# Bias rows of the weights by DMA and a VectorE subtraction, in place of TensorE folding, in a mixture-of-experts block

**Trace summary.** One profiled execution on the slowest core, in us unless ns is written; L12 is line 12 of the kernel. 1 busy time (PEld: TensorE's weight loads), 2 busy tenths in 40 slices (PEclk: granted clock), 3 DMA queues, 4 the chain that ended last, 5 costly groups with the idle time before them and its releaser, 6 DMA issues.

```text
span 629.9 us, 12118 instructions
## 1 busy us (share of the span) xinstructions
PE 517.9 (82%) x3146; PEld 423.7 (67%) x3146; DVE 405.1 (64%) x1455; ACT 311.4 (49%) x734; POOL 303.2 (48%) x365
## 2 busy tenths in 40 slices
PE   5596759999988898879788978987888999998960
PEld 4333538888877777767677767776767787776750
DVE  7764355566546798576754679865766556666656
ACT  4235325655545566545344546754644555555520
POOL 5788077500007882345620488414555027777740
PEclk9999999999988999998888999988989999999995
DMA  8722213322324221012223332101123332222407
GB/s 273 221 61 86 49 52 108 93 59 60 96 69 99 73 62 27 27 49 73 82 74 99 82 86 63 35 19 51 52 70 87 103 82 72 73 77 74 114 27 200
DMA packets 71751, 51.31 MB, mean 81 GB/s; under 512 B 10191, under 2 KB 65398, under 8 KB 71690
## 3 DMA queue, kind: packets, MB, share of 16 engines
q1 hardware_dynamic: 63274, 33.50, 20.2%
q0 software_dynamic: 8416, 17.06, 9.2%
HBM read 25.95 MB, written 25.03 MB: 81 GB/s over the span
## 4 chain that ended last, share of the span: by engine, by line
PE 48%; DVE 20%; issue 10%; DMA 7%; ACT 6%; POOL 6%; SPq 3%; DVEq 0%; POOLq 0%; ACTq 0%
PE bank L776 7%; PE bank L766 7%; PE bank L777 6%; PE bank L758 4%; DVE X L1156 4%; PE bank L760 3%; PE bank L759 3%; DMA y_units<-expert_rows,result_i 3%; POOL y_units L454 3%; PE bank L697 3%; POOL expert_rows_by_token L462 2%; PE bank L666 2%; PE bank L751 2%; DMA slot_rows<-fill 2%; DVE hl L1126 2%
## 5 line engine op out<-in xcount | busy, mean ns | idle before, releaser
L1126 DVE TENSOR_TENSOR hl<-bank,hh 128x512 fp32r<-128x512 f32 x156 | 107.7, 690 | 122.8 <-ACT hh L559 119.2
L776 PE MATMUL bank<-W2p,hh 128*128 x624 | 170.6, 306 | 3.6 <-DVE yt L1136 3.1
L405 POOL DMA_INDIRECT slot_rows<-XN,slot_i x128 | 128.5, 1004 | 74.3 <-DVE slot_i L970 38.0
L777 PE MATMUL bank<-W2p,hl 128*128 x624 | 157.5, 285 | 0.0
L454 POOL DMA_INDIRECT y_units<-expert_rows,result_i x96 | 93.2, 971 | 128.7 <-DMA expert_rows<-yt 69.4
L776 PEld LDWEIGHTS bank<-W2p,hh 128*128 128x128 f32 x624 | 121.3, 194 | 15.3 <-issue 10.9
L555 ACT ACTIVATE hb<-bank 128x512 f32<-128x512 f32 x156 | 93.6, 600 | 71.8 <-PE bank L760 71.5
L777 PEld LDWEIGHTS bank<-W2p,hl 128*128 128x128 f32 x624 | 121.5, 195 | 0.0
L551 ACT ACTIVATE xh<-bank 128x128 fp32r<-128x128 f32 x156 | 43.3, 278 | 141.9 <-PE bank L751 141.9
L766 PE MATMUL bank<-ident,hb 128*128 128x128 f32 x624 | 99.0, 283 | 15.5 <-DVE hl L1126 11.2
L766 PEld LDWEIGHTS bank<-ident,hb 128*128 128x128 f32 x624 | 76.0, 145 | 45.5 <-issue 29.4
(11 more groups left out here) (186 smaller groups left out, 686.7 us busy)
## 6 DMA issues: line engine op xcount, KB each, us to landing
xg<-slot_rows SPq DMA_DIRECT2D x156, 66.0 KB, 1.9
expert_rows<-yt SPq DMA_DIRECT2D x117, 64.0 KB, 1.5
slot_rows<-fill SPq DMA_DIRECT2D x32, 66.0 KB, 1.8
X<-in_L_attn_x_dram SPq DMA_DIRECT2D x8, 256.0 KB, 4.8
W1p<-in_L_ffn_W_dram SPq DMA_DIRECT2D x2, 1024.0 KB, 9.3
slot_rows<-XN,slot_i POOLq DMA_INDIRECT x128, 2.7
out_dram<-X SPq DMA_DIRECT2D x16, 128.0 KB
y_units<-expert_rows_by_token SPq DMA_DIRECT2D x8, 256.0 KB, 5.4
```

What stands on the lines that cost most here:

```text
L405: G.indirect_dma_start(out=xs[phase], out_offset=bass.IndirectOffsetOnAxis(ap=slot_i[:, layer, t, k:k + 1], axis=0), in_=rows, in_offset=N ...
L776: M.matmul(o, hh[:, n % 2, c * P:(c + 1) * P], wc, start=(c == 0), stop=False)
L777: last = M.matmul(o, hl[:, n % 2, c * P:(c + 1) * P], wc, start=False, stop=(c == FC - 1))
L1126: V.tensor_tensor(hl[:, n % 2, :], bank[2][:, :], hh[:, n % 2, :], ALU.subtract).then_inc(s_hl, 1)
```

**Starting point.**

| | before |
|---|---|
| median of 3 runs | 634.73 us (631.51 to 635.65) |
| profiled execution, own time / span | 631.67 / 629.9 us |
| PE, DVE, ACT, POOL busy over the span | 517.9, 405.1, 311.4, 303.2 us |
| 0 to 28 us: busy PE, DVE, ACT, POOL | 12.94, 20.28, 9.81, 17.73 us; DMA share 0.88, 273 GB/s |
| 28 to 54 us | 25.27, 16.35, 6.54, 21.18 us; DMA share 0.27, 81 GB/s |
| 54 to 72 us | 11.84, 3.30, 10.34, 8.21 us; DMA share 0.21, 56 GB/s |
| 72 to 85 us | 4.34, 11.19, 1.29, 5.05 us; DMA share 0.09, 29 GB/s |
| granted PE clock: 0 to 160, 160 to 300, 300 to 630 us | 1.00, 0.96, 0.94 |

**Computes.**

```python
def _layernorm(x, eps=1e-05):
    m, v = jnp.mean(x, -1, keepdims=True), jnp.var(x, -1, keepdims=True)
    return (x - m) / jnp.sqrt(v + eps)

def ffn(x, router_w, router_b, W1, b1, W2, b2):          # x: (16, 256, 128)
    logits = x @ router_w + router_b                      # (128, 8)
    scores, idx = jax.lax.top_k(logits, 2)
    gates = softmax(scores)
    # sum over the 2 chosen experts of gate * (relu(x @ W1[e] + b1[e]) @ W2[e] + b2[e])
    ...

def attn(x, Wq, bq, Wd, bd, Wu, bu, Wo, bo):
    q = (x @ Wq + bq).reshape(b, t, 16, 8)
    kv = ((x @ Wd + bd) @ Wu + bu).reshape(b, t, 16, 16)
    ...
    return out.reshape(b, t, 128) @ Wo + bo

x = x + 0.5 * ffn(_layernorm(x), ...)
x = x + attn(_layernorm(x), ...)
x = x + 0.5 * ffn(_layernorm(x), ...)
```

**Patch.** The last row of each of router_w, Wq, Wd and W1 comes from the bias by its own DMA. The old last row of W comes broadcast to 127 partitions, and VectorE subtracts it in place. The products with `centre`, `e_last` and `last_of` on TensorE fall away, with what prepared them, as do the copies out of the PSUM banks; Wd is transposed by one PE transpose. The high and low parts of W1 are made in two pieces of 4 experts instead of eight of one. The order of the engines changes with it: ScalarE splits W2 first and W1 between the groups 4 to 6, and VectorE splits bo earlier.

```diff
 # sync engine
+            def with_bias(dst, last, w, bias, signal):
+                sp.dma_start(dst[0:LAST, :], w[0:LAST, :]).then_inc(signal, 16)
+                sp.dma_start(dst[LAST:P, :], bias.rearrange("(a n) -> a n", a=1)).then_inc(signal, 16)
+                sp.dma_start(last[0:LAST, :], w[LAST:P, :].rearrange("a n -> (a n)").partition_broadcast(LAST)).then_inc(signal, 16)
...
-            sp.dma_start(rw_raw[:, :], router_w[:, :]).then_inc(s_rw, 16)
-            sp.dma_start(rb_row[:, :], router_b.rearrange("(a n) -> a n", a=1)).then_inc(s_rw, 16)
+            with_bias(rw, rw_last, router_w, router_b, s_rw)
...
             for c in range(2):
-                sp.dma_start(W1p[:, c * E // 2:(c + 1) * E // 2, 1, :].bitcast(fp32),
-                             W1[c * E // 2:(c + 1) * E // 2, :, :].rearrange("e p f -> p e f")).then_inc(s_wraw[c], 16)
-                if c == 0:
-                    sp.dma_start(b1_raw[:, :], b1[:, :]).then_inc(s_b1, 16)
+                e = slice(c * E // 2, (c + 1) * E // 2)
+                sp.dma_start(W1p[0:LAST, e, 1, :].bitcast(fp32), W1[e, 0:LAST, :].rearrange("e p f -> p e f")).then_inc(s_wraw[c], 16)
+                sp.dma_start(W1p[LAST:P, e, 1, :].bitcast(fp32), b1[e, :].unsqueeze(0)).then_inc(s_wraw[c], 16)
+                sp.dma_start(w1_last[0:LAST, e, :], W1[e, LAST, :].partition_broadcast(LAST)).then_inc(s_wraw[c], 16)
+            with_bias(wq, wq_last, Wq, bq, s_w)
+            with_bias(wd, wd_last, Wd, bd, s_w)
...
 # ScalarE
-            def w1_high(e):
-                act.wait_ge(s_wp, e + 1)
-                A_.activation(W1p[:, e, 0, :], bank[4 + e % 4][:, :], ACT.Copy).then_inc(s_wh, 1)
+            def w1_high(c):
+                act.wait_ge(s_wc, c + 1)
+                e = slice(c * E // 2, (c + 1) * E // 2)
+                A_.activation(W1p[:, e, 0, :], W1p[:, e, 1, :].bitcast(fp32), ACT.Copy).then_inc(s_wh, 1)
...
             first_copy_xT(3)
-            act.wait_ge(s_b1, 16)
-            A_.activation(b1_h[:, :], b1_raw[:, :], ACT.Copy).then_inc(s_b1s, 1)
-            for e in range(4):
-                w1_high(e)
             w2_high(0)
-            for e in range(4, E):
-                w1_high(e)
             w2_high(1)
-            for q in range(HG, GROUPS):
+            first_normalise(4, range(GT))
+            first_copy_xT(4)
+            w1_high(0)
+            first_normalise(5, range(GT))
+            first_copy_xT(5)
+            w1_high(1)
+            for q in range(6, GROUPS):
                 first_normalise(q, range(GT))
                 first_copy_xT(q)
...
 # TensorE
-            def fold_w1(e):
-                ...
-                M.matmul(o, centre[:, :], W1p[:, e, 1, :].bitcast(fp32), start=True, stop=False)
-                M.matmul(o, last_of[:, e, :], b1_h[:, :], start=False, stop=False)
-                M.matmul(o, last_of[:, e, :], b1_l[:, :], start=False, stop=True).then_inc(s_wp, 1)
...
             first_totals(0)
-            for e in range(E):
-                fold_w1(e)
             for q in range(HG, GROUPS):
                 first_transpose(q)
                 first_logits(q)
-            pe.wait_ge(s_w, 128)
-            pe.wait_ge(s_wl, E)
-            M.matmul(bank[5][:, 0:D], centre[:, :], wq_raw[:, :], start=True, stop=False)
-            M.matmul(bank[5][:, 0:D], e_last[:, :], bq_row[:, :], start=False, stop=True)
-            M.matmul(bank[6][0:R, 0:P], wd_raw[:, :], centre[:, :], start=True, stop=False)
-            M.matmul(bank[6][0:R, 0:P], bd_row[:, :], e_last[:, :], start=False, stop=True).then_inc(s_fw, 1)
+                if q == HG:
+                    pe.wait_ge(s_w, 160)
+                    pe.wait_ge(s_wdc, 1)
+                    M.transpose(bank[6][0:R, 0:P], wd[:, :], ident[:, :]).then_inc(s_fw, 1)
...
 # VectorE
+            def w1_less_last(c):
+                dv.wait_ge(s_wraw[c], 48)
+                e = slice(c * E // 2, (c + 1) * E // 2)
+                less_last(W1p[0:LAST, e, 1, :].bitcast(fp32), w1_last[0:LAST, e, :]).then_inc(s_wc, 1)
...
             for q in range(HG, GROUPS):
                 first_statistics(q)
-            for e in range(4):
-                w1_low(e)
+            w1_less_last(0)
+            w1_less_last(1)
+            dv.wait_ge(s_w, 160)
+            less_last(wd[0:LAST, :], wd_last[0:LAST, :]).then_inc(s_wdc, 1)
+            less_last(wq[0:LAST, :], wq_last[0:LAST, :]).then_inc(s_wqc, 1)
             first_table(0)
             results(0)
+            w1_low(0)
             w2_low(0)
-            for e in range(4, E):
-                w1_low(e)
+            w1_low(1)
             w2_low(1)
+            bo_h, bo_l = (bo_hl[:, i, :, :] for i in range(2))
+            ...
             first_choose(3)
             first_place(3)
             first_table(1)
             results(1)
-            dv.wait_ge(s_w, 128)
-            ...
```

More of the change, by code:

```diff
@@ L103, in build_macaron_block @@
         b2_all = sb("b2_all", [P, E * D])
[L104 to L108, removed]
+        rw, rw_last = sb("rw", [P, E]), sb("rw_last", [P, E])
+        wq, wq_last = sb("wq", [P, D]), sb("wq_last", [P, D])
+        wd, wd_last = sb("wd", [P, R]), sb("wd_last", [P, R])
         wdT = sb("wdT", [R + 1, P])
@@ L113, in build_macaron_block @@
         bo_row, bo_hl = sb("bo_row", [1, D]), sb("bo_hl", [1, 2, PT, D], f32r)
[L115 to L118, removed]
+        ident = sb("ident", [P, P])
         ones_r, ones_f = sb("ones_r", [1, P], f32r), sb("ones_f", [1, P])
@@ L173, in build_macaron_block @@
         y_units = sb("y_units", [P, 2 * YL, PT, K, D])
-        b1_raw = y_units[0:E, 0, :, :, :].rearrange("p a b c -> p (a b c)")
-        last_f = y_units[0:E, 1:3, :, :, :].rearrange("p u a b c -> p (u a b) c")
+        w1_last = y_units[:, :, :, :, :].rearrange("p u a b c -> p (u a b c)").rearrange("p (e f) -> p e f", e=E)
         qe, qr, qT, oT = (sb(n, [P, 2, PT * P]) for n in ("qe", "qr", "qT", "oT"))
@@ L187, in build_macaron_block @@
         s_x, s_w = [sem(f"x_group_loaded{g}") for g in range(GROUPS)], sem("small_weights")
-        s_rw, s_b1, s_b2 = sem("router_weights"), sem("b1_loaded"), sem("b2_loaded")
+        s_rw, s_b2 = sem("router_weights"), sem("b2_loaded")
         s_wraw = [sem(f"W_part_loaded{c}") for c in range(4)]
@@ L192, in build_macaron_block @@
         s_fw, s_fr = sem("folded_small_in_psum"), sem("folded_small")
-        s_wp, s_wh, s_wl = sem("W1_in_psum"), sem("W1_high"), sem("W1_low")
+        s_wdc, s_wqc = sem("Wd_less_last_row"), sem("Wq_less_last_row")
+        s_wc, s_wh, s_wl = sem("W1_less_last_row"), sem("W1_high"), sem("W1_low")
         s_w2h, s_w2l = sem("W2_high"), sem("W2_low")
-        s_sel, s_b1s = sem("selectors"), sem("b1_split")
         s_st0, s_mv0, s_ve0, s_pw0, s_rs0, s_tp0, s_xT0, s_lg0 = (sem(n) for n in (
@@ L276, in _ @@
             for c in range(2):
-                sp.dma_start(W1p[:, c * E // 2:(c + 1) * E // 2, 1, :].bitcast(fp32),
-                             W1[c * E // 2:(c + 1) * E // 2, :, :].rearrange("e p f -> p e f")).then_inc(s_wraw[c], 16)
-                if c == 0:
-                    sp.dma_start(b1_raw[:, :], b1[:, :]).then_inc(s_b1, 16)
[L281 to L284, removed]
+                e = slice(c * E // 2, (c + 1) * E // 2)
[4 more added lines that the diff above has]
+            with_bias(wd, wd_last, Wd, bd, s_w)
+            for dst, src in ((wu_raw[0:R, :], Wu[:, :]), (wu_raw[R:R + 1, :], bu.rearrange("(a n) -> a n", a=1)), (wo[:, :], Wo[:, :]),
+                             (bo_row[:, :], bo.rearrange("(a n) -> a n", a=1))):
                 sp.dma_start(dst, src).then_inc(s_w, 16)
@@ L364, in _ @@
             po.wait_ge(s_ident, 1)
[L366 to L369, removed]
             G.affine_select(out=onward[:, :, :], in_=onward[:, :, :], compare_op=ALU.is_gt, fill=0.0, base=0,
@@ L415, in head_masks @@
                 G.memset(heads[:, :], 1.0).then_inc(s_cz, 1)
-                po.wait_ge(s_cz, 6)
+                po.wait_ge(s_cz, 5)
                 G.affine_select(out=head_mask, in_=head_mask, compare_op=ALU.is_ge, fill=0.0, base=0,
@@ L420, in head_masks @@
                                 pattern=[[-HD, H]], channel_multiplier=1).then_inc(s_cz, 1)
-                po.wait_ge(s_cz, 8)
+                po.wait_ge(s_cz, 7)
                 G.affine_select(out=head_mask, in_=head_mask, compare_op=ALU.is_gt, fill=0.0, base=HD,
@@ L516, in gates @@
                 A_.activation(ex[:, l, t], dm[:, l, t], ACT.Exp).then_inc(s_ex, 1)
-            act.wait_ge(s_fw, 1)
-            A_.activation(rw[:, :], bank[4][:, 0:E], ACT.Copy).then_inc(s_fr, 1)
             first_normalise(0, (0, 2))
@@ L527, in _ @@
             first_copy_xT(3)
-            act.wait_ge(s_b1, 16)
-            A_.activation(b1_h[:, :], b1_raw[:, :], ACT.Copy).then_inc(s_b1s, 1)
-            for e in range(4):
-                w1_high(e)
             w2_high(0)
-            for e in range(4, E):
-                w1_high(e)
```

(79 more changed lines are left out.)

**Predicted.** The tile loop was taken as TensorE-bound and unchanged, so the prologue's gain should be the kernel's: 16.1 us less 2.5 and 3.2, plus 0.85, leaves 11.2, counted as 10. Likeliest 625 us, range 619 to 631.

**Outcome.** Run time went up by 24.3%.

| | before | after |
|---|---|---|
| median of 4 runs each (lowest to highest) | 635.06 us (631.51 to 635.65) | 788.78 us (784.97 to 791.09) |
| ratio, 95% interval | | 1.2427 (1.2369 to 1.2485) |
| span of the profiled execution | 629.9 us | 789.4 us |
| PE, DVE, ACT, POOL busy | 517.9, 405.1, 311.4, 303.2 us | 496.1, 407.9, 309.7, 298.7 us |
| VectorE's first `xl` (the first expert tile is in) | 85.43 us | 237.74 us |

The kernel became 24% slower, with 22 us less work on TensorE and about as much on the others as before. So the time was added as waiting, not as work. Nearly all of it lies ahead of the first expert tile: 237.74 - 85.43 = 152.3 us, against 153.7 us between the medians. (`xl` is the low part of a tile of tokens, the first thing that VectorE makes for an expert tile.)

What follows compares the result with a forecast made beforehand.

Steps and rivals of the forecast that it cites:

- ScalarE could begin group 4 once the tokens' rstd and shift are there: Prologue: without the foldings, group 4 starts when GpSimd's shift is ready (39.7 us), not at 55.8; at most 16.1 us gained.
- the sum: Prologue: 16.1 us gained, less 2.5 and 3.2, plus 0.85, leaves 11.2; 10 us counted because of the scatter.
- spread badly over the DMA engines, W1 and W2 land some 20 us later: Strongest case for slower, in the prologue's 127-partition loads: VectorE, waiting for W1, holds everything; about 645 us, slower 0.07.
- the forecast term: Prologue: the new VectorE subtraction of W1's last row slows GpSimd while it computes rstd; 2.5 us taken off.
- The two ScalarE copies that make W1's high parts: Prologue: standing between groups on ScalarE, each copy adds about 1.6 us, 3.2 us together.
- VectorE's split of bo: End of prologue: moving this split off the tail gives 0.85 us back.
- the terms: Prologue: the 16.1 us gain less 2.5 and 3.2, plus 0.85, which leaves 11.2 us.
- The bound: Prologue: first half's scatter slips to about 71 us, so the first tile can't start before about 75; 10 us counted.

**Why the prediction was wrong.**

**The main cause.** The change loads W1 in rows 0 to 126 and broadcasts the old last row to 127 partitions. A DMA over 127 partitions ran on one of the 16 DMA engines, as far as share and rate show it: over two stretches of 42 us the DMA share was 0.07, about one engine's worth, and the rate 25 GB/s. Four such transfers of 1,016 KB took about 42 us each, W2 waited behind them in the same queue, and the first expert tile came at 237.7 us, not 85.4. With nothing but these transfers and the small ones of the same shape recut (112 + 15 partitions, broadcasts to 128) the changed kernel took 623.2 us, not 788.8. With the kernel before and only its W1 loads cut at 127 rows, it took 689.7 us, not 635.4. The Trainium skill states the rule in "DMA: Bandwidth & Descriptors", section "Why a DMA increments its semaphore by 16 and not by 1": the number of engines is the largest up to 16 that divides the slowest dimension of both sides, with 127 partitions as its example of one engine. The share of 0.07 at 127 agrees. So do two runs of the kernel before with its W1 loads cut at other rows: at 122 the sync queue stood half as long (21.9 us for 43.8), and at 126 the share was 0.97.

**"ScalarE could begin group 4 once the tokens' rstd and shift are there", for a gain of up to 16.1 us.** This is the step that failed. Group 4 is the first of the second half of the tokens, and rstd and shift are the inputs of its norm, which GpSimd makes. ScalarE splits W2 ahead of group 4, in program order, and the sum took W2 to be there: it had no term for the new shape of the transfers. The second half of W2 landed at 203.7 us. Group 4 began 149.7 us later than before, at 205.55 us in place of 55.84, not earlier.

**The transfers over 127 partitions "spread badly over the DMA engines, W1 and W2 land some 20 us later": about 645 us, and 7% for slower.** The mechanism was named as the other side, and its size was wrong by a factor of seven: the subtractions from W1, which wait for its transfers, were done at 187.3 us in the changed kernel and at 39.1 us once the transfers were recut, 148 us apart. The last wait was another than named there, too: not VectorE's for W1 ahead of its first table, but ScalarE's for W2, which was queued behind W1. It could have been worked out ahead: the kernel before moved 273 GB/s at a share of 0.88 in its first 28 us, so all 16 engines would give 310 and one 19.4. Four transfers of 1.04 MB at 19.4 GB/s are 214 us, an estimate for one engine; the rate was in fact 25 GB/s, and at that the four take 166 us. A shape of which no row of the kernel before gave the price deserved more than 7% and its worst case in numbers.

**The rest of the sum nearly held, which only the changed kernel with its transfers recut shows (623.2 us).** There group 4 starts with GpSimd's shift. POOL is GpSimd; its instructions in that kernel, start us and length us:

```profile
33.95 0.96 POOL L401 DMA_INDIRECT slot_rows<-XN,slot_i  x1 [0.30 <-issue]
35.21 2.56 POOL L401 DMA_INDIRECT slot_rows<-XN,slot_i  x1 [0.30 <-issue]
38.08 1.90 POOL L401 DMA_INDIRECT slot_rows<-XN,slot_i  x1 [0.30 <-issue]
39.99 2.96 POOL L389 TENSOR_TENSOR rs<-ve,minus_half 128x16 f32<-128x16 f32 x1
43.03 0.31 POOL L391 TENSOR_TENSOR shift<-minus_mean,rs 128x16 f32<-128x16 f32 x1
```

and VectorE (DVE) of the same kernel, same columns:

```profile
34.65 4.49 DVE L1021 TENSOR_TENSOR W1p<-W1p,y_units 127x2048 f32<-127x2048 f32 x2
```

- Shift there: 43.3 us, against 39.7 before; 2.5 us of delay were forecast and 3.6 came. The two GpSimd instructions that lie under the new subtraction took 2.56 and 1.90 us, their neighbours 0.96. That is 2.5 us, the forecast term. The other 1.0 us the sum left out: GpSimd's scatter (DMA_INDIRECT) began 1.4 us later (17.28 us for 15.86), less 0.45 us by which one scatter instruction had been longer before. In the changed kernel as it was, where no subtraction ran at that time, the shift came 1.1 us late, too. The start goes back to the tokens: VectorE got the second group at 6.67 us for 5.31, and the token loads stand later in the sync queue (from 3.04 us, for 2.22), behind more small loads for the router's weights. No run changed that alone.
- Group 4 then starts at 43.4 us, 12.5 us earlier than in the kernel before, where 13.6 were forecast.
- The two ScalarE copies that make W1's high parts, now between the groups: from group 4 to the last logits it takes 19.26 us for 15.81, so 3.45; forecast 3.2.
- VectorE's split of bo, moved off the end of the prologue: 0.8 us; forecast 0.85.
- The sum, 12.47 - 3.45 + 0.78 = 9.80 us, is what the first tile comes earlier by (75.63 for 85.43). Forecast were 11.2 by the terms, and 10 with the scatter of the first half's rows, which the first tile waits for, as a bound. That the 10 is so near is luck: the scatter didn't end last. GpSimd issued the last of the first half by 68.0 us, and the chain ran through VectorE's routing and gates. The bound had taken 1.2 us off the terms, and the 1.0 us that the terms left out came to about as much.
- 625 us was forecast and 623.2 measured with this repaired shape. The medians are 12.2 us apart (interval 9.1 to 15.7 us), the start of the tiles 9.8. The 2.4 us between lie within that interval; where they come from stays open.

So without the folding on TensorE the first tile came about 10 us earlier, as forecast; the transfers that replace it cost 165.6 us in the shape that the change gave them.

**What to carry to other kernels.**

Leaving out one row of 128 is not a saving of 1/128: it can turn a spread transfer into one on a single engine. Keep partition counts of large DMAs at a number with a divisor near 16 (126 cost no time here, though its loads ran slower where nothing waited for them; 112 + 15 did well), broadcast to all 128 partitions even where 127 are used, and look at the DMA share in windows: 0.07 was one engine's worth of work here. Where the chain names a tiny DMA with tens of us, look at the transfers ahead of it in its queue, and at what big load stands behind it.

**What the runs showed of the hardware.**

- A DMA over 127 partitions moved 25 GB/s of 2 KB rows, load or broadcast alike, at a DMA share of 0.07, which is about one engine of 16; with 122 partitions the queue stood half as long as with 127 (21.9 for 43.8 us), at a share of 0.15 and 58 GB/s.
- With W1 loaded over 126 partitions the engines were as busy as with 128 (shares of 1.04 and 1.07 from 14 to 20 us) and moved less, 224 GB/s for 316. Other loads ran in the same stretch, and no run took them apart.
- Such a transfer held the issuing queue: the load itself was issued in 0.74 us, the very next DMA stood for 38.85 us, and W2's loads, over 128 partitions, waited in line too.
- GpSimd's indirect DMA instructions grew from 0.96 to between 1.90 and 2.56 us while a VectorE subtraction over 127x2048 fp32 elements, both operands in SBUF, was running. The Trainium skill, "SBUF — State Buffer", section "SBUF: two separate sides", states that a VectorE instruction with two SBUF inputs and a GpSimd instruction that reads SBUF share a port pair, which one of them holds for its whole length. The stretched instructions fit this; no run here took the two apart.
- TensorE of the changed kernel was idle for 178 us (29.2 to 207.2 us), and the granted clock stood at 1.00, the level of 2.4 GHz, in every window read up to the first tiles, the one behind the idle stretch (204 to 238 us) among them.
